# Pairing VectorE's normalisation steps, moving an operand from PSUM to SBUF, and one store in place of two

## Chip, cores and metric

The kernel runs on the 8 cores of one Trainium2 chip. Each core works on its own batch element and no core waits for another. The metric is the device time of the slowest core, in microseconds (us). The engines are named as the profile names them: PE is TensorE, DVE is VectorE, ACT is ScalarE, POOL is GpSimd, and SP issues DMAs.

## What is computed

Input x is (8, 2048, 1024) in float32. One layer runs over it: an attention-like block with a gated scan along the sequence, then a soft mixture of 8 experts.

```
x = x + attn(layernorm(x))
x = x + ffn(layernorm(x))

attn(u): h = u / max(norm(u), 1e-12) * sqrt(D) * gamma      # over the last axis
         q, kv, a = split(h @ w_qkva.T, 3)
         a = sigmoid(a);  y[t] = a[t] * y[t-1] + kv[t];  return q * y
ffn(u):  gate = softmax(u @ Wg + bg)                        # 8 experts
         h = relu(u @ W1[e] + b1[e]);  y = h @ W2[e] + b2[e]
         return sum over e of gate[e] * y[e]
```

Here D is 1024 and each expert has 128 hidden units.

## The kernel before

Each core keeps its batch element transposed: 1024 features lie on the partitions as KC = 8 slices of 128, and the sequence of 2048 lies on the free axis. It is handled in NCH = 4 chunks of TC = 512 columns. A slice of a chunk is thus a tile of 128 x 512. All weights stay in SBUF as bf16.

A chunk c goes through these stages. *LN1* (emitS1, emitSq, emitS2, emitRows1, emitRep1) gets mean and scale of each column with matmuls against a column of ones and broadcasts them over the partitions; ACT copies them as bf16 into rm_bf (slot 1 the mean, slot 0 the scale). DVE then subtracts (emit_h_mul: tbf = xbf - mean) and multiplies (emitPairs2: hbf = tbf * scale), slice by slice. *B* (emitB, emit_q) runs the three projections; PE fills ps_kv, ps_a and ps_q, ACT makes the sigmoid in asig, DVE scans into y_sb and multiplies by q, and POOL adds the residual x into x2. *C* (emitC) gets the statistics of x2. *LN2* (emitRep2, emitLn2) replicates them in PSUM in ps_rep (slot 1 the mean, slot 0 the scale), and DVE copies both slots to asig in SBUF. DVE normalises slices 0 to 4 and reads ps_rep; POOL normalises slices 5 to 7 and reads asig. *Scores and experts* (emitScores, emitSum, emitSumInv, emitDtail, emitE1) use hbf; PE takes the scores slice by slice, k = 0 to 7, each behind the engine that made it. *Outputs* (emitY2grp, emitOuts, emitStore) are eight output slices d, added to x2 by DVE and stored by SP.

The order of work is written out by hand in run_schedule; each engine runs its list in order, and counters (semaphores) tie them together. The outputs of chunk c - 1 are woven into chunk c: output matmuls 0 and 1 after C, 2 and 3 after the replication, then LN2, then DVE's additions 2 and 3, then 4 and 5, the scores, and 6 and 7. So DVE's additions 2 and 3 stand behind LN2 in DVE's list, and PE's scores wait for addition 2, whose bank they reuse:

```
def _sc(tensor):
    ...
    if c > 0:
        tensor.wait_ge(s_dve.h, ck[c - 1]["out"][2])
```

On POOL, the square of the whole next chunk (emitSq, one instruction of 128 x 4096) stands behind the three slices of LN2. The products of LN1 for the next chunk stand at the end of the expert stage, and the first projection of the next chunk takes them one at a time. The last chunk is stored in two halves: slices 0 to 3 once addition 3 is done, slices 4 to 7 after addition 7. A wait inside DVE on its own counter makes a step wait for the end of the one before.

Of the kernel before, what the change touches and what calls it, by code (L numbers as in the profile page):

```python
# [7 lines left out]
ALU = mybir.AluOpType  # L8
# [3 lines left out]
KC = 8  # L12
E = 8
# [14 lines left out]
def build_program(T=2048, TC=512):  # L28
    NCH = T // TC
# [15 lines left out]
    outT_v = outT.rearrange("(a p) t -> p a t", p=128)  # L45
# [6 lines left out]
    with stack:  # L52
# [5 lines left out]
        b2_bf = sb("b2_bf", [E, D], BF16)  # L58
# [9 lines left out]
        xbf = sb("xbf", [128, KC, TC], BF16)  # L68
        rm_bf = sb("rm_bf", [128, 2, TC], BF16)
        rm2_bf = sb("rm2_bf", [128, 2, TC], BF16)  # L70
        tbf = sb("tbf", [128, KC, TC], BF16)
        xsq = tbf
        hbf = sb("hbf", [128, KC, TC], BF16)
        y_sb = sb("y_sb", [128, KC, TC], F32)
        x2_sb = sb("x2_sb", [128, KC, TC], F32)
        x2_sb2 = sb("x2_sb2", [128, KC, TC], F32)
        asig = sb("asig", [128, 2, TC], F32)
# [8 lines left out]
        def x2buf(c):  # L86
            return x2_sb if c % 2 == 0 else x2_sb2
# [9 lines left out]
        ps_kv = ps("ps_kv", [128, 2, TC])  # L97
        ps_a = ps("ps_a", [128, 2, TC])
        ps_rep = ps("ps_rep", [128, 2, TC])
# [8 lines left out]
        s_st = Sem(stack, nc, "s_st")  # L108
        s_mm = Sem(stack, nc, "s_mm")
        s_dve = Sem(stack, nc, "s_dve")  # L110
# [17 lines left out]
        def on(eng, fn):  # L128
            state["on"](eng, fn)

        def rec(d, key, sem):
            if state["counting"]:
                d[key] = sem.n

        def rec_i(lst, i, sem):
            if state["counting"]:
                lst[i] = sem.n

        def init(d, key):
            if state["counting"]:  # L140
                d[key] = [0] * KC

        ck = [dict() for _ in range(NCH)]
# [218 lines left out]
        def emit_h_mul(c, ks, first):  # L362
            K = ck[c]

            def _m(vector):
                if first:
                    vector.wait_ge(s_act.h, K["evac1"])
                    vector.wait_ge(s_ldxb.h, K["ld_xbf"])
                for k in ks:
                    ii = vector.tensor_tensor(tbf[:, k, :], xbf[:, k, :],  # L370
                                              rm_bf[:, 1, :], ALU.subtract)
                    s_dve.inc(ii)
            on("vector", _m)

        def emitPairs2(c, cprev):
            K = ck[c]
            init(K, "pair")

            def _s(vector):
                vector.wait_ge(s_dve.h, s_dve.n)  # L380
                for k in range(KC):
                    if cprev is not None:
                        vector.wait_ge(s_mm.h, ck[cprev]["h1k"][k])
                    ii = vector.tensor_tensor(hbf[:, k, :], tbf[:, k, :],
                                              rm_bf[:, 0, :], ALU.mult)
                    s_dve.inc(ii)
                    rec_i(K["pair"], k, s_dve)
            on("vector", _s)
            rec(K, "dve_h", s_dve)

# [192 lines left out]
        def emitLn2(c):  # L583
            K = ck[c]
            init(K, "ln2k")
            NDVE = 5
            for k in range(NDVE):
                def _ln2(vector, k=k):
                    s_dve.inc(vector.tensor_tensor(y_sb[:, k, :], x2buf(c)[:, k, :],
                                                   ps_rep[:, 1, :], ALU.subtract))  # L590
                    vector.wait_ge(s_dve.h, s_dve.n)
                    ii = vector.tensor_tensor(hbf[:, k, :], y_sb[:, k, :],
                                              ps_rep[:, 0, :], ALU.mult)
                    s_dve.inc(ii)
                on("vector", _ln2)
                rec_i(K["ln2k"], k, s_dve)
            for k in range(NDVE, KC):
                def _ln2g(gpsimd, k=k):
                    if k == NDVE:
                        gpsimd.wait_ge(s_dve.h, K["dve_evac"])  # L600
                    s_gp.inc(gpsimd.tensor_tensor(y_sb[:, k, :], x2buf(c)[:, k, :],  # L601
                                                  asig[:, 1, :], ALU.subtract))
                    gpsimd.wait_ge(s_gp.h, s_gp.n)
                    ii = gpsimd.tensor_tensor(hbf[:, k, :], y_sb[:, k, :],
                                              asig[:, 0, :], ALU.mult)
                    s_gp.inc(ii)
                on("gpsimd", _ln2g)
                rec_i(K["ln2k"], k, s_gp)
            if state["counting"]:
                K["dve_ln2"] = K["ln2k"][NDVE - 1]  # L610
                K["gp_ln2"] = K["ln2k"][KC - 1]
            K["n_dve_ln2"] = NDVE
# [198 lines left out]
        def emitY2grp(c, ds, next_c):  # L811
            K = ck[c]
            if state["counting"]:
                K.setdefault("mm_y2", [0] * KC)
                K.setdefault("out", [0] * KC)

            for d in ds:
                def _y2(tensor, d=d):
                    if d == 0:
                        tensor.wait_ge(s_dve.h, K["h1g"][E - 1])  # L820
                        if next_c is not None:
                            tensor.wait_ge(s_dve.h, ck[next_c]["scan"][KC - 1])
                    if d >= 4:
                        tensor.wait_ge(s_dve.h, K["out"][d - 4])
                    pb, bi = (ps_kv if d % 4 < 2 else ps_a), d % 2
                    tensor.matmul(pb[:, bi, :], b2_bf[:, d * 128:(d + 1) * 128],
                                  g_bf[:], start=True, stop=False)
                    for e in range(E):
                        ii = tensor.matmul(pb[:, bi, :],  # L829
                                           w2_bf[:, e, d * 128:(d + 1) * 128],  # L830
                                           h1g[:, e, :],
                                           start=False, stop=(e == E - 1))
                    s_mm.inc(ii)
                on("tensor", _y2)
                rec_i(K["mm_y2"], d, s_mm)

            K["y2_final"] = next_c is None

        def emitOuts(c, ds):
            K = ck[c]  # L840
            for d in ds:
                def _out(vector, d=d):
                    vector.wait_ge(s_mm.h, K["mm_y2"][d])
                    pb, bi = (ps_kv if d % 4 < 2 else ps_a), d % 2
                    ii = vector.tensor_tensor(x2buf(c)[:, d, :], pb[:, bi, :],
                                              x2buf(c)[:, d, :], ALU.add)
                    s_dve.inc(ii)
                on("vector", _out)
                rec_i(K["out"], d, s_dve)

        def emitStore(c):
            K = ck[c]
            tsl = slice(c * TC, (c + 1) * TC)

            if c == NCH - 1:
                def _st(sync):
                    sync.wait_ge(s_dve.h, K["out"][3])
                    sync.dma_start(out=outT_v[:, 0:4, tsl],
                                   in_=x2buf(c)[:, 0:4, :]).then_inc(s_st.h, 16)
                    sync.wait_ge(s_dve.h, K["out"][E - 1])  # L860
                    sync.dma_start(out=outT_v[:, 4:8, tsl],
                                   in_=x2buf(c)[:, 4:8, :]).then_inc(s_st.h, 16)
                on("sync", _st)
                s_st.n += 32
                rec(K, "st", s_st)
                return

            def _st(sync):
                sync.wait_ge(s_dve.h, K["out"][E - 1])
                sync.dma_start(out=outT_v[:, :, tsl], in_=x2buf(c)[:]).then_inc(s_st.h, 16)  # L870
            on("sync", _st)
            s_st.n += 16
            rec(K, "st", s_st)

        def run_schedule():
# [23 lines left out]
            for c in range(NCH):  # L899
# [4 lines left out]
                if c > 0:  # L904
                    emitY2grp(c - 1, [0, 1], c)
                    emitOuts(c - 1, [0, 1])
# [4 lines left out]
                if c > 0:  # L911
                    emitY2grp(c - 1, [2, 3], c)
                emitLn2(c)
                if c > 0:
                    emitOuts(c - 1, [2, 3])
                if c > 0:
                    emitY2grp(c - 1, [4, 5], c)
                    emitOuts(c - 1, [4, 5])
# [8 lines left out]
                if c + 1 < NCH:  # L927
                    emitPairs2(c + 1, c)
                    emitH1g(c, E - 1)
# [42 lines left out]
def _get_nc(T, TC):  # L972
    key = (T, TC)
    if key not in _NC_CACHE:
        _NC_CACHE[key] = build_program(T, TC)
    return _NC_CACHE[key]
# [45 lines left out]
```

## Time and profile before

| | |
|---|---|
| time, median of 2 runs | 514.46 us (513.91 to 515.0) |
| the profiled execution | 514.75 us |
| its span, slowest core (5) | 513.2 us |
| spans of the 8 cores | 500.7 to 513.2 us |
| PE, DVE, ACT, POOL busy | 80%, 46%, 22%, 20% of the span |
| mean granted TensorE clock, core 5 | 0.884 of full |

The span runs from the first to the last instruction of a core; some 1.5 us lie around it. A busy share is an average over all stages, so it doesn't tell which engine the others wait for at a given place. That is read from the chain of work that ended last and from the timeline: a row there gives start, duration, engine, line, what is written and read, and in brackets how long the engine had been idle and what released it.

### The profile page before, as it was taken

How to read it: one execution, taken by the hardware profiler on the slowest of the kernel's cores; microseconds unless marked ns; L12 is line 12 of the kernel's file. 1: busy time of each engine (PE TensorE's matmuls, PEld its weight loads, DVE VectorE, ACT ScalarE, POOL GpSimd, SP SyncE). 2: the span in 40 equal slices, each digit the busy share in tenths (PEclk: the TensorE clock that was granted, in tenths of full speed). 3: DMA queues.
4: the chain of work that ended last, by engine and by line, in shares of the span. 5: the costliest groups of instructions: out<-in, count | busy, mean ns of one | idle time of the engine just before them, and what ended most of it. 6: DMA issues, size and time to landing. Idle time of an engine off the chain costs nothing.

```text
span 513.2 us, 4770 instructions; the slowest of 8 cores (500.7 to 513.2 us)
## 1 busy us (share of the span) xinstructions
PE 408.0 (80%) x1540; PEld 149.9 (29%) x1540; DVE 236.8 (46%) x356; ACT 114.0 (22%) x179; POOL 102.0 (20%) x76
## 2 busy tenths in 40 slices
PE   1334499834698999759979999779989998788985
PEld 0101144301132444213322444223323443233332
DVE  0355333442656443347476334337465434574322
ACT  1220001450025101710213112610223103512200
POOL 6000002400900022306500022209100023050000
PEclk9955799985588999987997999978979999999888
DMA  7999995082000000370210000540400000004004
GB/s 113 226 172 158 160 168 91 1 201 45 0 0 2 0 1 1 94 152 1 111 54 1 1 0 2 168 78 0 163 1 1 0 1 0 1 1 163 2 0 163
DMA packets 18247, 32.06 MB, mean 62 GB/s; under 512 B 672, under 2 KB 4768, under 8 KB 18224
## 3 DMA queue, kind: packets, MB, share of 16 engines
q0 software_dynamic: 9584, 14.98, 19.0%
q1 hardware_dynamic: 8640, 16.79, 9.9%
q8 instruction: 13, 0.21, 0.2%
q14 instruction: 10, 0.08, 0.1%
HBM read 38.35 MB, written 8.39 MB: 91 GB/s over the span
## 4 chain that ended last, share of the span: by engine, by line
PE 61%; DMA 17%; DVE 11%; issue 3%; ACT 2%; another core or an unknown queue 2%; POOL 1%; DVEq 0%; ACTq 0%; POOLq 0%
PE ps_kv L415 11%; PE ps_a L434 10%; PE ps_q L483 10%; DMA xbf<-xT 9%; PE ps_kv L724 8%; DMA wq_bf<-wqT 8%; PE ps_a L829 6%; PE ps_kv L829 3%; PE ps_a L724 3%; DVE rows L235 3%; PE ps_q L288 2%; PE ps_a L627 1%; PE ps_rep L567 1%; PE ps_rep L774 1%
## 5 line engine op out<-in xcount | busy, mean ns | idle before, releaser
L506 POOL TENSOR_TENSOR x_sb<-x_sb,y_sb 128x512 f32<-128x512 f32 x32 | 40.5, 1265 | 270.6 <-DVE y_sb L494 270.5
L415 PE MATMUL ps_kv<-hbf,wq_bf 128*128 128x512 bf16 x256 | 67.3, 392 | 17.3 <-DVE hbf L891 7.9
L434 PE MATMUL ps_a<-hbf,wq_bf 128*128 128x512 bf16 x256 | 62.1, 387 | 5.8 <-DVE wq_bf L199 5.8
L457 DVE TENSOR_TENSOR_SCAN y_sb<-asig,carry,ps_kv 128x512 f32<-128x512 f32 x24 | 30.7, 1280 | 62.5 <-ACT asig L446 62.5
L483 PE MATMUL ps_q<-hbf,wq_bf 128*128 128x512 bf16 x256 | 59.2, 379 | 0.0
L446 ACT ACTIVATE asig<-ps_a 128x512 f32<-128x512 f32 x32 | 19.1, 597 | 158.5 <-PE ps_a L434 158.5
L724 PE MATMUL ps_kv<-hbf,w_bf 128*128 128x512 bf16 x192 | 49.5, 413 | 0.0
L288 PE MATMUL ps_q<-xbf,statc 128*1 128x512 bf16 x32 | 13.9, 604 | 35.6 <-DMA xbf<-xT 35.6
L415 PEld LDWEIGHTS ps_kv<-hbf,wq_bf 128*128 128x128 bf16 x256 | 25.4, 100 | 55.9 <-issue 30.7
L434 PEld LDWEIGHTS ps_a<-hbf,wq_bf 128*128 128x128 bf16 x256 | 25.1, 99 | 36.9 <-issue 7.9
L829 PE MATMUL ps_a<-h1g,w_bf 128*128 128x512 bf16 x128 | 33.9, 412 | 0.0
L483 PEld LDWEIGHTS ps_q<-hbf,wq_bf 128*128 128x128 bf16 x256 | 25.1, 98 | 30.2 <-issue 0.6
L829 PE MATMUL ps_kv<-h1g,w_bf 128*128 128x512 bf16 x128 | 31.9, 395 | 0.0
L601 POOL TENSOR_TENSOR y_sb<-x_sb,asig 128x512 f32<-128x512 f32 x12 | 15.2, 1267 | 83.7 <-DVE asig L578 83.7
L805 DVE TENSOR_TENSOR h1g<-y_sb,ps_rep 128x512 bf16<-128x512 f32 x24 | 16.2, 686 | 26.1 <-ACT y_sb L784 20.9
L235 DVE RECIPROCAL rows<-rows 1x512 f32<-1x512 f32 x8 | 26.7, 3341 | 0.8
L724 PEld LDWEIGHTS ps_kv<-hbf,w_bf 128*128 128x128 bf16 x192 | 18.9, 104 | 27.3 <-issue 10.5
L784 ACT ACTIVATE y_sb<-ps_kv,b1s 128x512 f32<-128x512 f32 x24 | 16.0, 678 | 43.5 <-PE ps_kv L724 43.5
L494 DVE TENSOR_TENSOR y_sb<-ps_q,y_sb 128x512 f32<-128x512 f32 x32 | 22.1, 692 | 7.4 <-PE ps_q L483 6.5
L218 DVE COPY rows<-ps_q 1x512 f32<-1x512 f32 x8 | 5.4, 675 | 34.4 <-PE ps_q L288 17.9
L315 POOL TENSOR_TENSOR tbf<-xbf 128x4096 bf16<-128x4096 bf16 x3 | 21.0, 7010 | 0.0
L211 ACT ACT_TABLE_LOAD x16 | 20.5, 1283 | 1.5 <-ACT y_sb L784 0.4
(82 smaller groups left out, 397.3 us busy)
## 6 DMA issues: line engine op xcount, KB each, us to landing
x_sb<-xT SPq DMA_DIRECT2D x4, 2048.0 KB, 14.1
wq_bf<-wqT POOLq DMA_DIRECT2D x3, 2048.0 KB, 41.3
outT<-x_sb SPq DMA_DIRECT2D x3, 2048.0 KB, 6.6
xbf<-xT POOLq DMA_DIRECT2D x3, 1024.0 KB, 16.6
w_bf<-w1p POOLq DMA_DIRECT2D x1, 2048.0 KB, 65.5
w_bf<-w2p POOLq DMA_DIRECT2D x1, 2048.0 KB, 76.4
outT<-x_sb SPq DMA_DIRECT2D x2, 1024.0 KB, 4.0
xbf<-xT POOLq DMA_DIRECT2D x2, 512.0 KB, 11.8
```

The source lines that it names most:

```text
L211: ii = scalar.activation(plscr[:], plscr[:], func)
L235: ii = vector.reciprocal(row(R_INV), row(R_S2))
L288: ii = tensor.matmul(ps_q[0:1, 0, :], statc[:], xbf[:, k, :], start=(k == 0), stop=(k == KC - 1))
L315: ii = gpsimd.tensor_tensor(xsq[:], xbf[:], xbf[:], ALU.mult)
L415: ii = tensor.matmul(ps_kv[:, j % 2, :], wq_bf[:, k, (8 + j) * 128:(9 + j) * 128], hbf[:, k, :], start=(k == 0), stop=(k == KC - 1))
L434: ii = tensor.matmul(ps_a[:, j % 2, :], wq_bf[:, k, (16 + j) * 128:(17 + j) * 128], hbf[:, k, :], start=(k == 0), stop=(k == KC - 1))
L457: s_dve.inc(vector.tensor_tensor_scan(y_sb[:, j, :], asig[:, j % 2, :], ps_kv[:, j % 2, :], init, ALU.mult, ALU.add))
L483: ii = tensor.matmul(ps_q[:, j % 2, :], wq_bf[:, k, j * 128:(j + 1) * 128], hbf[:, k, :], start=(k == 0), stop=(k == KC - 1))
L494: ii = vector.tensor_tensor(y_sb[:, j, :], ps_q[:, j % 2, :], y_sb[:, j, :], ALU.mult)
L506: ii = gpsimd.tensor_tensor(x2buf(c)[:, j, :], x_sb[:, j, :], y_sb[:, j, :], ALU.add)
L724: ii = tensor.matmul(pb[:, BM[e] % 2, :], w1_bf[:, k, e * 128:(e + 1) * 128], hbf[:, k, :], start=(k == 0), stop=(k == KC - 1))
L829: ii = tensor.matmul(pb[:, bi, :], w2_bf[:, e, d * 128:(d + 1) * 128], h1g[:, e, :], start=False, stop=(e == E - 1))
```

## The change

It does four things. In LN1, two neighbouring slices are subtracted by one DVE instruction of 128 x 1024 elements, and multiplied by one; the operand from rm_bf is read twice by a broadcast. The boot of chunk 0 keeps its single steps. In LN2, DVE's slices 0 and 1, and 2 and 3, are fused in the same way, slice 4 stays single; mean and scale are read from asig in place of ps_rep, and the first step waits for the copy to asig. The last chunk is stored by one DMA after the last addition. And the bank index in the output matmuls is written differently, with the same value (this part of the diff is left out here).

```
--- before.py
+++ after.py
@@ -366,9 +366,19 @@
                 if first:
                     vector.wait_ge(s_act.h, K["evac1"])
                     vector.wait_ge(s_ldxb.h, K["ld_xbf"])
-                for k in ks:
-                    ii = vector.tensor_tensor(tbf[:, k, :], xbf[:, k, :],
-                                              rm_bf[:, 1, :], ALU.subtract)
+                ks2 = list(ks)
+                while ks2:
+                    if len(ks2) >= 2 and ks2[1] == ks2[0] + 1:
+                        k = ks2[0]
+                        ks2 = ks2[2:]
+                        ii = vector.tensor_tensor(
+                            tbf[:, k:k + 2, :], xbf[:, k:k + 2, :],
+                            rm_bf[:, 1:2, :].to_broadcast([128, 2, TC]),
+                            ALU.subtract)
+                    else:
+                        k = ks2.pop(0)
+                        ii = vector.tensor_tensor(tbf[:, k, :], xbf[:, k, :],
+                                                  rm_bf[:, 1, :], ALU.subtract)
                     s_dve.inc(ii)
             on("vector", _m)
 
@@ -378,13 +388,15 @@
 
             def _s(vector):
                 vector.wait_ge(s_dve.h, s_dve.n)
-                for k in range(KC):
+                for k in range(0, KC, 2):
                     if cprev is not None:
-                        vector.wait_ge(s_mm.h, ck[cprev]["h1k"][k])
-                    ii = vector.tensor_tensor(hbf[:, k, :], tbf[:, k, :],
-                                              rm_bf[:, 0, :], ALU.mult)
+                        vector.wait_ge(s_mm.h, ck[cprev]["h1k"][k + 1])
+                    ii = vector.tensor_tensor(
+                        hbf[:, k:k + 2, :], tbf[:, k:k + 2, :],
+                        rm_bf[:, 0:1, :].to_broadcast([128, 2, TC]), ALU.mult)
                     s_dve.inc(ii)
                     rec_i(K["pair"], k, s_dve)
+                    rec_i(K["pair"], k + 1, s_dve)
             on("vector", _s)
             rec(K, "dve_h", s_dve)
 
@@ -584,16 +596,31 @@
             K = ck[c]
             init(K, "ln2k")
             NDVE = 5
-            for k in range(NDVE):
-                def _ln2(vector, k=k):
-                    s_dve.inc(vector.tensor_tensor(y_sb[:, k, :], x2buf(c)[:, k, :],
-                                                   ps_rep[:, 1, :], ALU.subtract))
-                    vector.wait_ge(s_dve.h, s_dve.n)
-                    ii = vector.tensor_tensor(hbf[:, k, :], y_sb[:, k, :],
-                                              ps_rep[:, 0, :], ALU.mult)
+            for k0 in (0, 2, 4):
+                def _ln2(vector, k0=k0):
+                    if k0 == 0:
+                        vector.wait_ge(s_dve.h, K["dve_evac"])
+                    if k0 < 4:
+                        s_dve.inc(vector.tensor_tensor(
+                            y_sb[:, k0:k0 + 2, :], x2buf(c)[:, k0:k0 + 2, :],
+                            asig[:, 1:2, :].to_broadcast([128, 2, TC]),
+                            ALU.subtract))
+                        vector.wait_ge(s_dve.h, s_dve.n)
+                        ii = vector.tensor_tensor(
+                            hbf[:, k0:k0 + 2, :], y_sb[:, k0:k0 + 2, :],
+                            asig[:, 0:1, :].to_broadcast([128, 2, TC]), ALU.mult)
+                    else:
+                        s_dve.inc(vector.tensor_tensor(y_sb[:, k0, :],
+                                                       x2buf(c)[:, k0, :],
+                                                       asig[:, 1, :], ALU.subtract))
+                        vector.wait_ge(s_dve.h, s_dve.n)
+                        ii = vector.tensor_tensor(hbf[:, k0, :], y_sb[:, k0, :],
+                                                  asig[:, 0, :], ALU.mult)
                     s_dve.inc(ii)
                 on("vector", _ln2)
-                rec_i(K["ln2k"], k, s_dve)
+                rec_i(K["ln2k"], k0, s_dve)
+                if k0 < 4:
+                    rec_i(K["ln2k"], k0 + 1, s_dve)
             for k in range(NDVE, KC):
                 def _ln2g(gpsimd, k=k):
                     if k == NDVE:
@@ -851,19 +876,6 @@
         def emitStore(c):
             K = ck[c]
             tsl = slice(c * TC, (c + 1) * TC)
-
-            if c == NCH - 1:
-                def _st(sync):
-                    sync.wait_ge(s_dve.h, K["out"][3])
-                    sync.dma_start(out=outT_v[:, 0:4, tsl],
-                                   in_=x2buf(c)[:, 0:4, :]).then_inc(s_st.h, 16)
-                    sync.wait_ge(s_dve.h, K["out"][E - 1])
-                    sync.dma_start(out=outT_v[:, 4:8, tsl],
-                                   in_=x2buf(c)[:, 4:8, :]).then_inc(s_st.h, 16)
-                on("sync", _st)
-                s_st.n += 32
-                rec(K, "st", s_st)
-                return
 
             def _st(sync):
                 sync.wait_ge(s_dve.h, K["out"][E - 1])
```

DVE's list in LN2 of chunk 0, before (y_sb and hbf are written; x_sb stands for the x2 buffer):

```order
L577 COPY asig<-ps_rep 128x512 [waits s_mm]
L578 COPY asig<-ps_rep 128x512
L589 TENSOR_TENSOR y_sb<-x_sb,ps_rep 128x512
L592 TENSOR_TENSOR hbf<-y_sb,ps_rep 128x512 [waits s_dve]
L589 TENSOR_TENSOR y_sb<-x_sb,ps_rep 128x512
L592 TENSOR_TENSOR hbf<-y_sb,ps_rep 128x512 [waits s_dve]
L589 TENSOR_TENSOR y_sb<-x_sb,ps_rep 128x512
L592 TENSOR_TENSOR hbf<-y_sb,ps_rep 128x512 [waits s_dve]
```

and now:

```order
L589 COPY asig<-ps_rep 128x512 [waits s_mm]
L590 COPY asig<-ps_rep 128x512
L604 TENSOR_TENSOR y_sb<-x_sb,asig 128x1024 [waits s_dve]
L609 TENSOR_TENSOR hbf<-y_sb,asig 128x1024 [waits s_dve]
L604 TENSOR_TENSOR y_sb<-x_sb,asig 128x1024
L609 TENSOR_TENSOR hbf<-y_sb,asig 128x1024 [waits s_dve]
L613 TENSOR_TENSOR y_sb<-x_sb,asig 128x512
L617 TENSOR_TENSOR hbf<-y_sb,asig 128x512 [waits s_dve]
```

Two steps of 1024 elements stand where four of 512 did, ps_rep is gone from them, and the first one has a wait.

DVE's list at the seam to chunk 1, from the second group of subtractions, before:

```order
L370 TENSOR_TENSOR tbf<-xbf,rm_bf 128x512 x3
L805 TENSOR_TENSOR h1g<-y_sb,ps_rep 128x512 [waits s_act,s_mm]
L370 TENSOR_TENSOR tbf<-xbf,rm_bf 128x512 x2
L384 TENSOR_TENSOR hbf<-tbf,rm_bf 128x512 [waits s_dve,s_mm]
L384 TENSOR_TENSOR hbf<-tbf,rm_bf 128x512 [waits s_mm] x7
```

and now:

```order
L374 TENSOR_TENSOR tbf<-xbf,rm_bf 128x1024
L380 TENSOR_TENSOR tbf<-xbf,rm_bf 128x512
L832 TENSOR_TENSOR h1g<-y_sb,ps_rep 128x512 [waits s_act,s_mm]
L374 TENSOR_TENSOR tbf<-xbf,rm_bf 128x1024
L394 TENSOR_TENSOR hbf<-tbf,rm_bf 128x1024 [waits s_dve,s_mm]
L394 TENSOR_TENSOR hbf<-tbf,rm_bf 128x1024 [waits s_mm] x3
```

The eight products became four, and PE's first projection still waits for each slice.

SP's list at the end, before:

```order
L253 DMA x_sb<-xT 128x8x512 [waits s_gp]
L870 DMA outT<-x_sb 128x8x512 [waits s_dve] x2
L858 DMA outT<-x_sb 128x4x512 [waits s_dve]
L861 DMA outT<-x_sb 128x4x512 [waits s_dve]
L52 UNCONDITIONAL_BRANCH [waits s_st]
```

and now:

```order
L253 DMA x_sb<-xT 128x8x512 [waits s_gp]
L882 DMA outT<-x_sb 128x8x512 [waits s_dve] x3
L52 UNCONDITIONAL_BRANCH [waits s_st]
```

The last chunk has one store of all eight slices, behind the last addition.

## Rows read from the trace of the kernel before

**Rows 1.** Spans and mean granted clock of the cores, the slowest one.

```profile
...
core 5: 513.2 us, clock 0.884
```

**Rows 2.** The page's chain that ended last, share of the span by engine.

```profile
...
PE 61%; DMA 17%; DVE 11%; issue 3%; ACT 2%; another core or an unknown queue 2%; POOL 1%; DVEq 0%; ACTq 0%; POOLq 0%
```

**Rows 3.** Timeline of LN2 in chunk 0: start us, us, engine, line, operation.

```profile
126.19 0.68 DVE L578 COPY asig<-ps_rep 128x512 f32<-128x512 f32 x1
126.79 0.68 DVE L589 TENSOR_TENSOR y_sb<-x_sb,ps_rep 128x512 f32<-128x512 f32 x1
127.03 1.26 POOL L601 TENSOR_TENSOR y_sb<-x_sb,asig 128x512 f32<-128x512 f32 x1 [24.09 <-DVE asig L578]
127.57 0.69 DVE L592 TENSOR_TENSOR hbf<-y_sb,ps_rep 128x512 bf16<-128x512 f32 x1
...
133.13 0.69 DVE L592 TENSOR_TENSOR hbf<-y_sb,ps_rep 128x512 bf16<-128x512 f32 x1
133.69 1.26 POOL L604 TENSOR_TENSOR hbf<-y_sb,asig 128x512 bf16<-128x512 f32 x1
...
133.96 1.86 PE L627 MATMUL ps_a<-hbf,wg_bf 128*128 128x512 bf16 x4 [0.81 <-DVE hbf L592]
```

**Rows 4.** Timeline, first output addition behind LN2, and scores, chunks 1 to 3.

```profile
242.30 1.28 DVE L845 TENSOR_TENSOR x_sb<-ps_a,x_sb 128x512 f32<-128x512 f32 x2
...
243.90 1.89 PE L627 MATMUL ps_a<-hbf,wg_bf 128*128 128x512 bf16 x8
...
352.58 1.28 DVE L845 TENSOR_TENSOR x_sb<-ps_a,x_sb 128x512 f32<-128x512 f32 x2
...
355.25 1.89 PE L627 MATMUL ps_a<-hbf,wg_bf 128*128 128x512 bf16 x8
...
458.11 1.28 DVE L845 TENSOR_TENSOR x_sb<-ps_a,x_sb 128x512 f32<-128x512 f32 x2
...
459.05 1.89 PE L627 MATMUL ps_a<-hbf,wg_bf 128*128 128x512 bf16 x8 [0.70 <-DVE x_sb L845]
```

**Rows 5.** Groups by line and shape: busy us, mean ns, idle before.

```profile
L315 POOL TENSOR_TENSOR tbf<-xbf 128x4096 bf16<-128x4096 bf16 x3 | 21.0, 7010 | 0.0
...
L601 POOL TENSOR_TENSOR y_sb<-x_sb,asig 128x512 f32<-128x512 f32 x12 | 15.2, 1267 | 83.7 <-DVE asig L578 83.7
...
L592 DVE TENSOR_TENSOR hbf<-y_sb,ps_rep 128x512 bf16<-128x512 f32 x20 | 13.8, 688 | 2.1
L589 DVE TENSOR_TENSOR y_sb<-x_sb,ps_rep 128x512 f32<-128x512 f32 x20 | 13.6, 680 | 0.0
...
L384 DVE TENSOR_TENSOR hbf<-tbf,rm_bf 128x512 bf16<-128x512 bf16 x24 | 8.3, 420 | 0.5 <-PE ps_rep L774 0.5
```

**Rows 6.** PE in the expert stage of chunk 1; last row: window, engines busy, PEclk.

```profile
263.31 1.90 PE L724 MATMUL ps_a<-hbf,w_bf 128*128 128x512 bf16 x8
...
267.65 1.89 PE L347 MATMUL ps_q<-rows,ones_f 1*128 1x512 f32 x2 [2.44 <-ACT rows L242]
...
270.33 3.59 PE L724 MATMUL ps_a<-hbf,w_bf 128*128 128x512 bf16 x8
...
270.30:273.80 3.50, 3.50 (x9) 1.01 (x8) 1.69 (x4) 1.37 (x2) 0.00 (x0) 0.50 0.00 0
```

**Rows 7.** Timeline of the seam between chunks 0 and 1.

```profile
165.02 0.75 DVE L370 TENSOR_TENSOR tbf<-xbf,rm_bf 128x512 bf16<-128x512 bf16 x2
...
165.95 2.77 DVE L384 TENSOR_TENSOR hbf<-tbf,rm_bf 128x512 bf16<-128x512 bf16 x8 [0.17 <-PE ps_rep L774]
...
166.52 2.72 PE L415 MATMUL ps_kv<-hbf,wq_bf 128*128 128x512 bf16 x8 [0.59 <-DVE hbf L384]
```

**Rows 8.** Timeline of the end; then the DMA groups of the stores, us to landing.

```profile
508.92 0.37 SPq L861 DMA_DIRECT2D outT<-x_sb  x1
...
outT<-x_sb SPq DMA_DIRECT2D x3, 2048.0 KB, 6.6
...
outT<-x_sb SPq DMA_DIRECT2D x2, 1024.0 KB, 4.0
```

More of the change, by code:

```diff
@@ L824, in _y2 @@
                         tensor.wait_ge(s_dve.h, K["out"][d - 4])
-                    pb, bi = (ps_kv if d % 4 < 2 else ps_a), d % 2
-                    tensor.matmul(pb[:, bi, :], b2_bf[:, d * 128:(d + 1) * 128],
+                    pb = ps_kv if d % 4 < 2 else ps_a
+                    tensor.matmul(pb[:, d % 2, :], b2_bf[:, d * 128:(d + 1) * 128],
                                   g_bf[:], start=True, stop=False)
                     for e in range(E):
-                        ii = tensor.matmul(pb[:, bi, :],
+                        ii = tensor.matmul(pb[:, d % 2, :],
                                            w2_bf[:, e, d * 128:(d + 1) * 128],
@@ L835, in emitY2grp @@
                 rec_i(K["mm_y2"], d, s_mm)
-            K["y2_final"] = next_c is None
         def emitOuts(c, ds):
@@ L843, in _out @@
                     vector.wait_ge(s_mm.h, K["mm_y2"][d])
-                    pb, bi = (ps_kv if d % 4 < 2 else ps_a), d % 2
-                    ii = vector.tensor_tensor(x2buf(c)[:, d, :], pb[:, bi, :],
+                    pb = ps_kv if d % 4 < 2 else ps_a
+                    ii = vector.tensor_tensor(x2buf(c)[:, d, :], pb[:, d % 2, :],
                                               x2buf(c)[:, d, :], ALU.add)
```

## The prediction

> **What bounds the kernel now.** I read the spans of the cores first, then the chain that ended last, then the timeline of each chunk on that chain. Core 5 is the slowest [rows 1], and its chain is PE for 61%, DMA for 17% and DVE for only 11% [rows 2]. So a faster DVE instruction counts only where PE or the last transfer waits for DVE. There are three such places. The first is the second layer norm of each chunk ("LN2": five of eight slices on DVE, three on POOL), behind which the gate scores of PE stand. The second is the seam between chunks, where PE takes the normalised slices of the next chunk as DVE makes them. The third is the last store.
>
> In chunk 0 PE stands idle and takes the scores one by one as LN2 yields them: the last DVE product starts at 133.13 and the other four scores run from 133.96 [rows 3]. POOL's last product ends at 133.69 + 1.26 = 134.95. The fourth of those scores starts near 135.24 (133.96 + 1.86, less 0.58 for one), so DVE and POOL both lie within 0.3 us of the end. In chunk 3 the scores wait for DVE's first output addition, which stands behind LN2 in DVE's order: 458.11 to 459.05, a step of 0.94 us. In chunks 1 and 2 PE is busy with the output matmuls of the chunk before, and by the same step the scores have a slack of 243.90 - 242.30 - 0.94 = 0.66 us and 355.25 - 352.58 - 0.94 = 1.73 us [rows 4].
>
> **LN2, DVE's side alone.** Ten instructions of 512 elements become four of 1024 and two of 512. One takes 0.68 to 0.69 us; the bf16 ones at the seam take 0.42 [rows 5]. If the 0.26 us between them is the price of handling one element at a time in place of two, 512 further f32 elements cost 0.52 us and a pair 1.21 us. Its upper bound is two singles, 1.37. Start to start, DVE goes on after 0.60 us without a wait (126.19 to 126.79) and after 0.78 with one (126.79 to 127.57) [rows 3]. A fused pair of steps then takes 1.12 + 1.30 = 2.42 us where two slices took 2 x 1.39 = 2.78: 0.36 saved, twice. The change adds a wait: the first subtraction now reads the copy in asig and so waits for the copy's end, which costs 0.78 - 0.60 = 0.18 us, with all of LN2 and the output additions queued behind it. Net: 0.54 us earlier. Chunk 3 gets all of it. Chunk 0 gets 0.1 us, since POOL's end at 134.95 and a handoff of 0.14 take over as the limit. Chunks 1 and 2 get nothing.
>
> **LN2, the side of the operands.** This is where I see the cost. Before, each of DVE's ten steps reads one tensor from SBUF and one from PSUM (ps_rep). Afterwards both come from SBUF, while POOL, released by the same copy, runs its own six steps on two SBUF tensors for the whole stretch. Today the two overlap freely: 12 POOL subtractions average 1267 ns next to DVE's 680 [rows 5]. But no row of this trace has a DVE instruction with two large SBUF tensors beside a POOL one: at the seam, where DVE does read two, POOL is idle. POOL needs 1.27 us for the 512 elements that DVE does in 0.68, as it would if its two inputs came one after the other through one path. If DVE's second SBUF input goes through POOL's path, there is nothing left to overlap, and the two engines take turns.
>
> The bounds of this cost are zero (full overlap as today) and the full sum of both. The full sum in chunk 0, from a first subtraction at 126.97: DVE 4 x 1.21 + 2 x 0.69 = 6.2 us, with five POOL steps of 1.27 = 6.35 us between them, ends DVE at 139.5 in place of 133.8, so 5.7 us later; POOL's sixth ends at 140.8 in place of 135.0, 5.8 us later. The scores follow by 5.7 us. Chunk 1 loses 5.7 - 0.7 = 5.0, chunk 2 5.7 - 1.7 = 4.0, chunk 3 5.7. Sum: 20.4 us. I take the full sum, for POOL's steps fill the stretch end to end, so any path shared for whole instructions gives it, and a path shared element by element gives not much less.
>
> The Trainium skill, page "SBUF — State Buffer", section "Who interferes with whom", states that a DVE instruction with two SBUF inputs contends with a GpSimd instruction that reads SBUF, and that the one to come second blocks for the whole instruction. By that rule it is the full sum; without it the price would be zero. The part of the rule that the trace can test, that one SBUF input does not contend, agrees: 1267 ns beside DVE's PSUM readers [rows 5].
>
> **TensorE's clock.** New idle time of about 5 us stands in front of the scores in each chunk. In chunk 1, eight matmuls take 1.90 us before a gap of 2.44 us on PE and 3.59 after it, with a granted clock of 0.50 there, the 1.2 GHz level [rows 6]. I charge 1.7 us for chunks 1 to 3, together 5.1. Chunk 0 already runs its scores at that level (1.86 us for four [rows 3]). The bounds are 0 and twice that.
>
> **The seam (LN1).** Subtractions and products of the chunks 1 to 3 go in pairs; the boot of chunk 0 is untouched. The first two groups of subtractions end in waits for ACT, which hide what they save (0.08 us each). The last pair goes from 0.75 to 0.68 us. The eight products start 0.336 us apart ((2.77 - 0.42) / 7) and PE takes each as it comes [rows 7]; four of 1024 at 0.60 apart end 0.29 us sooner. PE then has two matmuls left instead of one, 0.22 us. Net 0.07 + 0.29 - 0.22 = 0.14 us, three times: -0.4 us. The waits for the old readers of hbf now come at k + 1; those matmuls are over before the products begin, so that costs nothing here.
>
> **The last store.** Two stores of 1 MB become one of 2 MB that starts when the second did, at 508.92. A store of 1 MB lands after 4.0 us, one of 2 MB after 6.6 [rows 8]. Nothing hides it: +2.6 us. Nothing is behind it on SP's queue but the final wait. The renaming of the bank index in the output matmuls changes no instruction.
>
> **The sum.** The profiled execution took 514.75 us, 513.2 in the span and 1.55 around it; it is 0.3 above the median. 514.75 + 20.4 + 5.1 - 0.4 + 2.6 = 542.5, less 0.3: **542 us**. The saving of the fused steps in LN2 is within the 20.4.
>
> **The rivals.**
> (a) *DVE and POOL go on overlapping.* 514.75 - 0.1 - 0.5 - 0.4 + 2.6 - 0.3 = 516 us, not slower in a measurable way. The mechanism is an own path for DVE's second input; it decides as soon as a POOL step beside a DVE pair keeps its 1.27 us. For it: the free overlap of today [rows 5]. Against it: that overlap is of another kind, with PSUM in it. Chance 0.20.
> (b) *Partial sharing,* where the two alternate element by element and part of each step is left free. Half of the waiting and half of the clock's cost: 516 + 13 = 529 us. Chance 0.08.
> (c) *POOL comes in first.* After its sixth step POOL squares the next chunk in a single instruction of 7.01 us [rows 5]. In a strict alternation that DVE opens (126.97 against POOL's 127.03), DVE is through by then. If POOL wins the first turn, DVE's last product may stand behind the square in chunks 0 to 2: 542 + 3 x 7.0 = 563 us. Chance 0.06.
> (d) *The repeated operand of the fused bf16 steps costs them their rate.* Each pair would cost 1.21 in place of 0.68 us: five pairs on the path, 2.65 us per seam, 8 us in all; with full overlap in LN2, 524 us. No row has such an operand. Chance 0.03. The Trainium skill, page "Vector Engine (DVE) Microarchitecture Reference", section "5.1 Performance modes", states that a row read again and again by a two-source op keeps two results per cycle; no run so far shows it.
> (e) Something that I overlook makes it faster by over 2%: 0.01. The whole saving that I can find is about 1 us.
>
> **How the numbers follow.** The forecast has 0.62; its own range is 530 (no cost of the clock, turns somewhat shorter than the rows' durations) to 553 (twice the clock's cost, and 0.1 us more at each turn). Without (a) less than 8 in 10 would be held, so the range goes down to 515; (c) is left out: 515 to 553. A measurement here can tell about 2%, or 10 us. Slower: 0.62 + 0.08 + 0.06 = 0.76. Within 2%: 0.20 + 0.03 = 0.23. Faster: 0.01.
>
> **What the profile afterwards would show.** POOL's subtractions and products in LN2 with a mean near 2 us or more, or gaps of a DVE step between them, and DVE's LN2 steps longer than 1.21 and 0.69 us: the turns. If POOL stays at 1.27 and DVE's pairs at 1.21, (a) holds and the main term is zero. The scores' wait on PE should name POOL or DVE and be near 5 us in each chunk. The seam's products should read 0.68 us, and the last store 6.6 us. The forecast is wrong if DVE's second SBUF input has its own path, or if POOL gets the first turn.

## The result and the profile after

The changed kernel takes 538.65 us against 515.04 us, a ratio of 1.0454 with a 95% interval from 1.0433 to 1.0475: some 23.5 us or 4.5% slower. The forecast was 542. Some runs of every kernel are some per cent longer, with the cores of a die at a lower granted clock; the times in us are medians of all runs, the ratios and their intervals leave such runs out, and differences to the kernel before are worked out from the ratios.

First the slowest core and the chain that ended last, as in [rows 1] and [rows 2].

```profile
core 1: 539.4 us, clock 0.862
...
PE 56%; DMA 17%; DVE 16%; issue 4%; ACT 2%; another core or an unknown queue 2%; POOL 1%; DVEq 0%; ACTq 0%; POOLq 0%
```

The span grew from 513.2 to 539.4 us. PE's share of the chain went from 61% to 56%, DVE's from 11% to 16%: PE waits more, and what it waits for is on DVE.

The timeline of LN2 in chunk 0, to be laid beside [rows 3]:

```profile
125.64 0.68 DVE L590 COPY asig<-ps_rep 128x512 f32<-128x512 f32 x1
...
126.42 1.23 DVE L604 TENSOR_TENSOR y_sb<-x_sb,asig 128x1024 f32<-128x1024 f32 x1
126.48 2.29 POOL L628 TENSOR_TENSOR y_sb<-x_sb,asig 128x512 f32<-128x512 f32 x1 [23.93 <-DVE asig L590]
127.75 2.10 DVE L609 TENSOR_TENSOR hbf<-y_sb,asig 128x1024 bf16<-128x1024 f32 x1
128.91 2.06 POOL L631 TENSOR_TENSOR hbf<-y_sb,asig 128x512 bf16<-128x512 f32 x1
129.77 2.28 DVE L604 TENSOR_TENSOR y_sb<-x_sb,asig 128x1024 f32<-128x1024 f32 x1
...
134.18 1.75 DVE L613 TENSOR_TENSOR y_sb<-x_sb,asig 128x512 f32<-128x512 f32 x1
...
136.03 1.56 DVE L617 TENSOR_TENSOR hbf<-y_sb,asig 128x512 bf16<-128x512 f32 x1
137.19 1.53 POOL L631 TENSOR_TENSOR hbf<-y_sb,asig 128x512 bf16<-128x512 f32 x1
...
137.74 1.86 PE L654 MATMUL ps_a<-hbf,wg_bf 128*128 128x512 bf16 x4 [2.33 <-DVE hbf L617]
```

DVE's first pair (L604) is alone when it starts and takes 1.23 us, where 1.21 was priced. From then on every step on both engines is stretched. The starts and ends give the turns. POOL's first step (L628) reads 2.29 us and ends at 128.77; DVE's pair ended at 127.65, so POOL worked for 1.12 us and waited for the rest. DVE's second step reads 2.10 and ends at 129.85, 1.08 after POOL's. So it goes to the end: 1.12 us for each POOL step, 1.08 for a pair of DVE, 0.55 and 0.54 for DVE's two singles (136.03 + 1.56 = 137.59). LN2 on DVE lasts 11.17 us from its first start, against 7.03 before, and POOL ends at 138.72. The last four scores start at 137.74, 11.32 us after DVE's first subtraction, against 7.17 before. LN2 on DVE is that long on all eight cores and in all four chunks: 11.16 to 11.19 us now, 7.02 to 7.04 before.

The first output addition behind LN2 and the scores in chunks 1 to 3, to be laid beside [rows 4]:

```profile
238.72 1.23 DVE L604 TENSOR_TENSOR y_sb<-x_sb,asig 128x1024 f32<-128x1024 f32 x1
...
249.82 1.27 DVE L870 TENSOR_TENSOR x_sb<-ps_a,x_sb 128x512 f32<-128x512 f32 x2
...
250.76 3.53 PE L654 MATMUL ps_a<-hbf,wg_bf 128*128 128x512 bf16 x8 [3.36 <-DVE x_sb L870]
...
367.41 1.27 DVE L870 TENSOR_TENSOR x_sb<-ps_a,x_sb 128x512 f32<-128x512 f32 x2
...
368.34 3.57 PE L654 MATMUL ps_a<-hbf,wg_bf 128*128 128x512 bf16 x8 [5.03 <-DVE x_sb L870]
...
477.89 1.27 DVE L870 TENSOR_TENSOR x_sb<-ps_a,x_sb 128x512 f32<-128x512 f32 x2
...
478.82 2.92 PE L654 MATMUL ps_a<-hbf,wg_bf 128*128 128x512 bf16 x8 [3.44 <-DVE x_sb L870]
```

PE now waits for that addition (L870) in all three chunks, by 3.36, 5.03 and 3.44 us, where on the core shown in [rows 4] it did so only in chunk 3. And it runs the eight scores in 3.53, 3.57 and 2.92 us where they took 1.89. The granted clock in the first of these stretches, PEclk being the third number from the end:

```profile
250.70:254.30 3.60, 3.53 (x8) 1.10 (x8) 1.59 (x3) 0.00 (x0) 3.60 (x2) 0.53 0.00 0
```

The groups by line and shape, to be laid beside [rows 5]:

```profile
L628 POOL TENSOR_TENSOR y_sb<-x_sb,asig 128x512 f32<-128x512 f32 x12 | 25.0, 2082 | 84.7 <-DVE asig L590 84.7
...
L631 POOL TENSOR_TENSOR hbf<-y_sb,asig 128x512 bf16<-128x512 f32 x12 | 22.6, 1885 | 1.7
...
L609 DVE TENSOR_TENSOR hbf<-y_sb,asig 128x1024 bf16<-128x1024 f32 x8 | 16.8, 2099 | 0.8
...
L604 DVE TENSOR_TENSOR y_sb<-x_sb,asig 128x1024 f32<-128x1024 f32 x8 | 14.0, 1753 | 0.4
...
L394 DVE TENSOR_TENSOR hbf<-tbf,rm_bf 128x1024 bf16<-128x1024 bf16 x12 | 7.5, 686 | 0.5 <-DVE tbf L374 0.5
```

POOL's subtractions went from 1267 to 2082 ns and its products to 1885 ns, with the same work. DVE's seam products (L394, 1024 elements in bf16) take 686 ns, so the repeated operand keeps the rate. The seam itself, beside [rows 7], and the stores, beside [rows 8]:

```profile
168.30 0.69 DVE L374 TENSOR_TENSOR tbf<-xbf,rm_bf 128x1024 bf16<-128x1024 bf16 x1
...
169.16 2.50 DVE L394 TENSOR_TENSOR hbf<-tbf,rm_bf 128x1024 bf16<-128x1024 bf16 x4 [0.17 <-DVE tbf L374]
...
170.00 2.40 PE L427 MATMUL ps_kv<-hbf,wq_bf 128*128 128x512 bf16 x8 [0.79 <-DVE hbf L394]
```

```profile
outT<-x_sb SPq DMA_DIRECT2D x4, 2048.0 KB, 6.6
```

### The profile page after: what moved, and what is told of

Same layout as the page of the kernel before. It is cut to its first block, busy times and chain, and to the rows that moved or that the text cites. A ratio compares the mean times of both kernels' runs of the same rounds, so it can differ in the third digit from the quotient of the medians.

```text
span 539.4 us, 4715 instructions; the slowest of 8 cores (524.1 to 539.4 us)
## 1 busy us (share of the span) xinstructions
PE 417.0 (77%) x1540; PEld 151.5 (28%) x1540; DVE 253.2 (47%) x319; ACT 114.0 (21%) x179; POOL 119.2 (22%) x76
## 4 chain that ended last, share of the span: by engine, by line
PE 56%; DMA 17%; DVE 16%; issue 4%; ACT 2%; another core or an unknown queue 2%; POOL 1%; DVEq 0%; ACTq 0%; POOLq 0%
PE ps_kv L427 10%; PE ps_a L446 10%; DMA xbf<-xT 9%; PE ps_q L495 9%; DMA wq_bf<-wqT 7%; PE ps_kv L751 7%; PE ps_a L856 4%; DVE hbf L609 3%; DVE y_sb L604 3%; PE ps_a L751 3%; DVE rows L235 2%; PE ps_a L654 2%; PE ps_q L288 2%; PE ps_q L331 2%
## 5 line engine op out<-in xcount | busy, mean ns | idle before, releaser
L628 POOL TENSOR_TENSOR y_sb<-x_sb,asig 128x512 f32<-128x512 f32 x12 | 25.0, 2082 | 84.7 <-DVE asig L590 84.7
L856 PE MATMUL ps_a<-h1g,w_bf 128*128 128x512 bf16 x128 | 36.1, 434 | 0.0
L654 PE MATMUL ps_a<-hbf,wg_bf 128*128 128x512 bf16 x32 | 13.9, 599 | 22.6 <-DVE x_sb L870 11.8
L631 POOL TENSOR_TENSOR hbf<-y_sb,asig 128x512 bf16<-128x512 f32 x12 | 22.6, 1885 | 1.7
L662 ACT ACTIVATE exg<-ps_a,bgs 8x512 bf16<-8x512 f32 x4 | 2.7, 678 | 91.7 <-PE ps_a L654 91.7
## 6 DMA issues: line engine op xcount, KB each, us to landing
xbf<-xT POOLq DMA_DIRECT2D x2, 512.0 KB, 11.8
```

Source lines behind the costliest of these rows:

```text
L631: ii = gpsimd.tensor_tensor(hbf[:, k, :], y_sb[:, k, :], asig[:, 0, :], ALU.mult)
L654: ii = tensor.matmul(ps_a[:, 0, :], wg_bf[:, k, :], hbf[:, k, :], start=(k == 0), stop=(k == KC - 1))
L856: ii = tensor.matmul(pb[:, d % 2, :], w2_bf[:, e, d * 128:(d + 1) * 128], h1g[:, e, :], start=False, stop=(e == E - 1))
```

## Experiments

All ratios are of a kernel to the kernel before, on the same chip.

**DVE's operands back in PSUM.** The changed kernel with this edit, in all of DVE's LN2 steps:

```
-                    if k0 == 0:
-                        vector.wait_ge(s_dve.h, K["dve_evac"])
...
-                            asig[:, 1:2, :].to_broadcast([128, 2, TC]),
+                            ps_rep[:, 1:2, :].to_broadcast([128, 2, TC]),
```

> The changed kernel with one thing undone: DVE's LN2 steps stay in pairs but read mean and scale from ps_rep in PSUM, and the wait on the copy goes with it. Theory of turns (DVE and POOL wait for each other when both read two SBUF tensors): POOL back to 1.27 us a step, DVE's pairs 1.21 us, LN2 on DVE about 6.3 us; about 516 us. Rival, the size of the steps (1024 elements with a repeated operand) is what costs: the pairs stay at 2 us and the time stays above 530 us.

Measured: 513.03 us, ratio 0.9961 (0.9924 to 0.9997). The groups by line:

```profile
L629 POOL TENSOR_TENSOR hbf<-y_sb,asig 128x512 bf16<-128x512 f32 x12 | 15.2, 1269 | 1.7
...
L607 DVE TENSOR_TENSOR hbf<-y_sb,ps_rep 128x1024 bf16<-128x1024 f32 x8 | 9.8, 1221 | 0.8
...
L602 DVE TENSOR_TENSOR y_sb<-x_sb,ps_rep 128x1024 f32<-128x1024 f32 x8 | 9.7, 1212 | 0.0
```

The pairs are as large as in the changed kernel, with the same repeated operand, and take 1.21 and 1.22 us; POOL is back at 1.27. So the size of the steps costs nothing. The edit took back where the two operands lie and, with it, the wait on the copy, which is 0.18 us per chunk by the rows; with the store still in one piece, nothing of the slowdown is left. So where the operands lie is the cost.

**The operands alone.** The kernel before, with ten single steps as they were, but from asig:

```
+                    if k == 0:
+                        vector.wait_ge(s_dve.h, K["dve_evac"])
-                                                   ps_rep[:, 1, :], ALU.subtract))
+                                                   asig[:, 1, :], ALU.subtract))
...
-                                              ps_rep[:, 0, :], ALU.mult)
+                                              asig[:, 0, :], ALU.mult)
```

> The kernel before with one thing changed: DVE's ten single LN2 steps read asig in SBUF (and the first waits for the copy). Theory of turns of whole instructions: six steps of POOL against ten of DVE, so DVE's last four meet POOL's square of 7.01 us in chunks 0 to 2 and one of them waits behind it; DVE's LN2 then ends about 6 us later in chunk 3 and about 12 us later in the others, and the time is about 550 us, over 545. Rival, sharing element by element with both going on at a reduced rate: DVE's steps all stretch to under 2 us, no step waits 7 us, about 530 us. Rival, only the pairs cost: 515 us.

Measured: 567.58 us, ratio 1.0983 (1.0913 to 1.1052). It is worse than the whole change. The timeline in chunk 0, at the end of POOL's six steps:

```profile
134.54 1.52 POOL L606 TENSOR_TENSOR hbf<-y_sb,asig 128x512 bf16<-128x512 f32 x1
134.86 1.75 DVE L591 TENSOR_TENSOR y_sb<-x_sb,asig 128x512 f32<-128x512 f32 x1
...
136.02 7.46 POOL L315 TENSOR_TENSOR tbf<-xbf 128x4096 bf16<-128x4096 bf16 x1
136.71 7.31 DVE L594 TENSOR_TENSOR hbf<-y_sb,asig 128x512 bf16<-128x512 f32 x1
143.95 0.68 DVE L591 TENSOR_TENSOR y_sb<-x_sb,asig 128x512 f32<-128x512 f32 x1
```

A product of 512 elements (L594) reads 7.31 us. The square (L315) had got its turn when DVE's step before had ended, and the product waited for all of it. Sharing element by element would have stretched both a little; here one engine waits for one whole instruction of the other. In chunk 3, without a square, DVE's LN2 lasts 12.9 us, in chunks 0 to 2 it lasts 19.5. By the way of the prediction this gives 12.5 + 11.8 + 10.8 + 5.9 = 41 us; the other 10 us fit PE's clock (0.835 over the span of the slowest core, 0.884 before), but were not isolated.

**POOL out of LN2.** The changed kernel with NDVE = 8 and all slices in pairs; ACT's wait for POOL's last reading of asig becomes one for DVE's (not shown):

```
-            NDVE = 5
-            for k0 in (0, 2, 4):
+            NDVE = 8
+            for k0 in (0, 2, 4, 6):
...
```

> The changed kernel with all eight slices of LN2 on DVE in four pairs from asig, and none on POOL. Theory of turns: with POOL idle a pair takes 1.23 us although all its operands are in SBUF, LN2 on DVE lasts about 9.8 us against 11.2 in the changed kernel, POOL's square of the next chunk runs before LN2, and the time is about 526 us (LN2 ends 3 us later than in the kernel before, and the store costs 2.6). Rival, reading two SBUF tensors is slow for DVE whatever POOL does: pairs at 2.1 us, LN2 about 17 us, over 550 us.

Measured: 531.21 us, ratio 1.032 (1.028 to 1.036). Timeline of chunk 0:

```profile
118.96 7.00 POOL L315 TENSOR_TENSOR tbf<-xbf 128x4096 bf16<-128x4096 bf16 x1 [16.07 <-DMA xbf<-xT]
...
125.06 1.99 DVE L604 TENSOR_TENSOR y_sb<-x_sb,asig 128x1024 f32<-128x1024 f32 x1
127.15 1.23 DVE L609 TENSOR_TENSOR hbf<-y_sb,asig 128x1024 bf16<-128x1024 f32 x1
128.30 1.22 DVE L604 TENSOR_TENSOR y_sb<-x_sb,asig 128x1024 f32<-128x1024 f32 x1
```

With both operands in SBUF but POOL idle, a pair takes 1.22 to 1.23 us. So it is not the place of the operand by itself either; it takes POOL's reads beside it. The one long pair (L604 at 125.06, 1.99 us) stands next to the end of the square, which ends at 118.96 + 7.00 = 125.96; the pair ends at 127.05, 1.09 us later, one turn. The time is 5 us above my figure. On the slowest core the square cut into the first pair of chunks 0 and 2 and made LN2 there 0.8 and 0.7 us longer than its 9.95 in the others (on another core one such pair read 3.46 us). And the scores of chunks 2 and 3, behind gaps of 4.48 and 3.81 us, took 3.57 and 3.32 us in place of 1.89, which is 3.1 us: my figure had no term for the clock.

**POOL opens.** The changed kernel with the two copies to asig swapped and POOL released by the first; POOL's first product still waits for both (not shown):

```
-                vector.tensor_copy(asig[:, 0, :], ps_rep[:, 0, :])
-                ii = vector.tensor_copy(asig[:, 1, :], ps_rep[:, 1, :])
+                s_dve.inc(vector.tensor_copy(asig[:, 1, :], ps_rep[:, 1, :]))
+                rec(K, "dve_evac1", s_dve)
+                ii = vector.tensor_copy(asig[:, 0, :], ps_rep[:, 0, :])
...
-                        gpsimd.wait_ge(s_dve.h, K["dve_evac"])
+                        gpsimd.wait_ge(s_dve.h, K["dve_evac1"])
...
```

> The changed kernel with the two copies to asig in the other order: the mean first, so POOL's first subtraction starts some 0.6 us before DVE's and opens the turns. Rival (c) of the prediction: DVE's last product falls behind the square of 7.01 us in chunks 0 to 2, and the time is about 555 to 560 us. If the engine that waits gets the next turn, DVE's last product still comes ahead of the square: no step of DVE over 2.4 us, 538 us within 2.

Measured: 544.46 us, ratio 1.059 (1.0555 to 1.0625). First and last turns in chunk 0:

```profile
125.36 1.25 POOL L629 TENSOR_TENSOR y_sb<-x_sb,asig 128x512 f32<-128x512 f32 x1 [22.09 <-DVE asig L589]
125.91 1.79 DVE L605 TENSOR_TENSOR y_sb<-x_sb,asig 128x1024 f32<-128x1024 f32 x1
...
135.57 1.52 POOL L634 TENSOR_TENSOR hbf<-y_sb,asig 128x512 bf16<-128x512 f32 x1
136.08 1.56 DVE L618 TENSOR_TENSOR hbf<-y_sb,asig 128x512 bf16<-128x512 f32 x1
137.06 7.46 POOL L315 TENSOR_TENSOR tbf<-xbf 128x4096 bf16<-128x4096 bf16 x1
```

POOL opens and DVE's first pair waits. But DVE's last product (L618) asks during POOL's sixth step and is served before the square, which shows 7.46 us because it now waits for 0.45. Rival (c) fell: the engine that waits gets the next turn, and the square comes ahead of a DVE step only if that step is not yet waiting. My figure of 538 was 6 us short. LN2 lasts 11.73 us in place of 11.17, which is 2.2 us over four chunks. The rest is not settled; what the traces show is PE reaching the broadcast of chunk 1's statistics after a gap of 2.44 us in place of 0.85, and running the next eight matmuls in 3.59 in place of 2.67 us.

**The clock by itself.** The changed kernel with 14 extra matmuls, their result unused, in front of the scores of chunks 1 to 3:

```
+                    for _ in range(14):
+                        tensor.matmul(ps_q[:, 1, :], ones_bf[:],
+                                      w2_bf[:, 0, 0:512],
+                                      start=True, stop=True)
                     tensor.wait_ge(s_dve.h, ck[c - 1]["out"][2])
```

> The changed kernel with 14 extra matmuls of 512 columns (result unused) in PE's new idle time in front of the scores of chunks 1 to 3. If the idle time costs clock as well as waiting: PEclk stays at 1.00 there, the eight scores take 1.9 us and not 3.5, and the time falls by 3 to 5 us to about 534.5. Rival, the clock loss is not caused by this gap: no change, 538.5. If the filler itself is in the way: up to 2 us slower.

Measured: 531.48 us, ratio 1.0321 (1.0272 to 1.0369), against 1.0454 for the changed kernel: 0.0133 x 515 = 6.9 us less (4.2 to 9.6 with both intervals), with more work on PE. The filler and the scores of chunk 1, and the window over both (PEclk third from the end):

```profile
249.24 3.19 PE L649 MATMUL ps_q<-w_bf,ones_bf 128*128 128x512 bf16 x14
...
252.26 1.89 PE L658 MATMUL ps_a<-hbf,wg_bf 128*128 128x512 bf16 x8
```

```profile
249.20:254.20 5.00, 4.95 (x23) 2.05 (x21) 3.75 (x5) 0.00 (x0) 4.86 (x3) 1.00 0.00 0
```

The scores take 1.89 us at a granted clock of 1.00; in the changed kernel they took 3.53 at 0.53. So of the 23.5 us, about 7 were not waiting but matmuls at the lower of the two clock levels after the waiting. The length of the gap alone doesn't settle the level: in the changed kernel the scores of chunk 3 took 2.92 us behind 3.44 us of waiting on core 1, and 1.89 us behind the same 3.44 us on core 6.

**The small parts alone.** The kernel before with the seam's pairs alone, of which the products are shown; the subtractions are paired as in the change:

```
-                for k in range(KC):
+                for k in range(0, KC, 2):
...
+                        hbf[:, k:k + 2, :], tbf[:, k:k + 2, :],
+                        rm_bf[:, 0:1, :].to_broadcast([128, 2, TC]), ALU.mult)
...
```

> The kernel before with the fused pairs of the seam (LN1) alone. Sum of the prediction: -0.4 us, 514.3; the products read 0.68 us for 1024 elements. Rival, the repeated operand halves the rate: 1.21 us a pair and +8 us.

Measured: 514.65 us, ratio 0.9986 (0.996 to 1.0013). No change can be told; the rival's 8 us are excluded. And with the single store alone:

```
-            if c == NCH - 1:
-                def _st(sync):
...
-                return
```

> The kernel before with the last chunk stored by one DMA of 2 MB. Sum of the prediction: +2.6 us, 517.3, with 6.6 us from issue to landing in place of 4.0. Rival, part of it is hidden by other cores' stores or by the end of the launch: less than 1.5 us.

Measured: 517.49 us, ratio 1.0045 (1.002 to 1.007), 2.3 us with 1.0 to 3.6. The store lands 6.5 us after its issue.

**Pairs without the operand, and two stores.** The changed kernel with the edit of the first experiment and the split store of the kernel before:

> All pairs of the change, but mean and scale read from PSUM and the last chunk stored in two halves. By the runs so far: the kernel before less what the pairs save on the path (0.1 + 0.7 in LN2, 0.4 at the seam) and less what PE's clock gains from shorter waits, about 511 to 513.5. Rival, the pairs are worth nothing: 514.7.

Measured: 512.88 us, ratio 0.9937 (0.9906 to 0.9968). The pairs are worth 3.2 us (1.6 to 4.8), within what was expected.

**Filling PE's wait for the load.** In emitS1, on top of that:

```
+                    for _ in range((0, 36, 22, 12)[c]):
+                        tensor.matmul(ps_rep[:, 0, :], ones_bf[:],
+                                      wq_bf[:, 0, 0:512],
+                                      start=True, stop=True)
                     tensor.wait_ge(s_ldxb.h, K["ld_xbf"])
```

> e7_pairs_psum_two_stores with 36, 22 and 12 extra matmuls (result unused) in PE's wait for the next chunk's bf16 load, in chunks 0 to 2. If PE's idle time costs clock at this place too: PEclk 1.0 through the statistics and the output matmuls behind them, 3 to 4.5 us less per chunk, 500 to 505 us. Rival, the clock falls all the same or the filler is in the way: 511 us or more.

Measured: 512.92 us, ratio 0.9925 (0.9893 to 0.9958), no gain that can be told over the kernel without it (0.9937), and not the 500 to 505 us expected. The statistics matmuls (L292) of the next chunk, seen in chunks 0, 1 and 2 on the slowest core:

```profile
119.48 3.50 PE L292 MATMUL ps_q<-xbf,statc 128*1 128x512 bf16 x8 [2.35 <-DMA xbf<-xT]
...
226.59 1.89 PE L292 MATMUL ps_q<-xbf,statc 128*1 128x512 bf16 x8 [1.43 <-DMA xbf<-xT]
...
336.07 3.57 PE L292 MATMUL ps_q<-xbf,statc 128*1 128x512 bf16 x8 [3.97 <-DMA xbf<-xT]
```

On this core the clock held where 1.43 us of idle time were left and fell where 2.35 and 3.97 were left. That is no rule: on core 0 of the same execution the eight matmuls took 1.89 us behind a gap of 3.78 us. So the filler was tried longer, (0, 46, 26, 28), to leave less of the gap.

> e9_fill_before_stats with 46, 26 and 28 extra matmuls in place of 36, 22 and 12, so that less than 1.5 us of idle time is left in front of the statistics of each chunk. If the rest of the gap decides whether the clock holds (it held behind 1.43 us and fell behind 2.35 and 3.97): the statistics take 1.9 us in all three chunks and the time is 505 to 508. Rival, no change from e9_fill_before_stats (512.9), or slower because the filler outlasts the load.

Measured: 507.15 us, ratio 0.9857 (0.9824 to 0.9891).

```profile
119.76 1.89 PE L292 MATMUL ps_q<-xbf,statc 128*1 128x512 bf16 x8 [0.89 <-DMA xbf<-xT]
...
227.03 1.89 PE L292 MATMUL ps_q<-xbf,statc 128*1 128x512 bf16 x8 [0.51 <-DMA xbf<-xT]
...
336.34 1.89 PE L292 MATMUL ps_q<-xbf,statc 128*1 128x512 bf16 x8 [0.36 <-DMA xbf<-xT]
```

All three now take 1.89 us. By the ratios this is 0.0080 x 515 = 4.1 us (1.7 to 6.5) less than the same kernel without the filler. It is 1.4% faster than the kernel before, which is clear of the interval but small, and 5.7% faster than the changed kernel.

## Why the prediction was right

*LN2, the operands.* Right in mechanism: the operands experiment, the PSUM experiment and the one with POOL idle show that DVE and POOL take turns of whole instructions when DVE reads two SBUF tensors and POOL reads SBUF, and in no other case tried. The term was mis-sized. Laid out as in the prediction, the scores (in chunk 0 the last four) came later than before, counted from LN2's first subtraction and with its 0.18 us of wait, by 4.3, 3.7, 2.6 and 4.3 us: 14.9 where I had 20.4. (That subtraction starts at 126.79, 235.35, 345.63 and 451.17 us before, and at 126.42, 238.72, 356.31 and 466.79 now.) The step that was off is the length of a turn. I charged the whole durations, 1.21, 0.69 and 1.27 us; a turn is 1.08, 0.54 and 1.12. About 0.14 us of a duration lies outside the turn and overlaps with the other engine's. DVE's end lies behind eleven steps, six of its own and five of POOL's; the first runs whole, and over the other ten this makes the 1.4 us per chunk. The Trainium skill's rule (page "SBUF — State Buffer", section "Who interferes with whom") is borne out, its full blocking by the product of 7.31 us; but the wait is not for quite the whole duration, as the turns show.

*TensorE's clock.* 5.1 us in the sum, 6.9 (4.2 to 9.6) measured. The reason was right. A single place in the expert stage was a fair price for each of the eight scores' own loss (1.7 us; 1.6, 1.7 and 1.0 in the trace), but in chunks 2 and 3 the first eight output matmuls behind them were slow too, with 3.48 and 3.18 us for 1.90.

*The store.* 2.6 us in the sum, 2.3 (1.0 to 3.6) measured alone.

*The seam.* 0.14 us each in the sum. From the start of the last subtractions to the end of the eight matmuls behind them it took 165.02 to 169.24 before [rows 7], 4.22 us, and takes 168.30 to 172.40 now, 4.10 us: 0.12 us saved. The whole is too small for the timing.

*The pairs and the wait in LN2.* A pair alone 1.23 us for 1.21; the wait on the copy is there (126.42 - 125.64 = 0.78). Without the turns the pairs save 3.2 us with their waits, more than the 1.0 us of the sum; the rest would be clock, which was not isolated.

Together 14.9 + 6.9 + 2.6 - 0.4 = 24.0 us; measured 23.5. The last two are the forecast's terms, and the 6.9 is known to 2.7 us, so that the sum closes within half a us is partly luck. So is the forecast's being only 3.4 us too high: its two errors, +5.5 and -1.8, have opposite signs.

*The rivals.* (a), free overlap, fell in the trace: POOL at 2082 ns. (b), sharing by element, fell with the product that waited for a whole square. (c) fell in the experiment that let POOL open. (d) fell at 686 ns a pair.

## What to carry to other kernels

Moving an operand from PSUM to SBUF can be the dearest part of an edit that looks like a saving: look at which engine reads SBUF at the same time, and count the SBUF tensors that each DVE instruction reads there. When two engines take turns, ask also what long instruction the other has next in its queue. And price a new wait of TensorE twice, once for the wait and once for the matmuls behind it that run at the lower clock; a filler of useless matmuls in such a gap is a cheap test of the second part, and here also a gain.

## What the runs showed of the hardware that I had not expected

- A turn is shorter than the duration: 1.08 us of 1.23, 0.54 of 0.69, 1.12 of 1.27.
- The engine that waits gets the next turn. DVE's last product was served between POOL's sixth step and the square that stood right behind it.
- Ten small steps against POOL cost more than six with the same elements: 51 us more than the kernel before against 23.5, though the latter has the single store in it. One of the ten waits for the other engine's long instruction in each of chunks 0 to 2 (LN2 19.5 us there, 12.9 in chunk 3); of the six none does.
- Adding 14 matmuls in each of three places made the changed kernel 6.9 us faster, and 100 in all, in another gap, made the better variant 4.1 us faster.
- Behind gaps of equal length the clock can hold on one core and fall on another: eight scores in 1.89 and in 2.92 us, both behind 3.44 us.
